# In the head, VectorE rounds the first token block before its wait for the tops, and GpSimd takes the last two rounding operations of each block

## What was changed

The last two operations of `fp8_tokens` (sum, and difference into `xq`) move from VectorE to GpSimd, which is told by a new semaphore `fm0_ready`, and does them for the four blocks in turn. VectorE's call for block 0 moves ahead of its wait for the tops, and that for block 1 from behind `linear_values(1)` to ahead of it.

```diff
@@ GpSimd, after lroot and ahead of normalise(0)
+            for c in range(4):
+                pool.wait_ge(fm0_ready, c + 1)
+                pool.tensor_tensor(fsum0, xs[:, c, :], fm0[:, c, :], ALU.add)
+                pool.drain()
+                pool.tensor_tensor(flat(xq[:, c, :, :]), fsum0, fm0[:, c, :], ALU.subtract)
+                pool.drain().then_inc(xq_ready, 1)
@@ VectorE, fp8_tokens(c)
                 exponents(fm0[:, c, :], xs[:, c, :])
-                dve.drain()
-                dve.tensor_tensor(fsum0, xs[:, c, :], fm0[:, c, :], ALU.add)
-                dve.drain()
-                dve.tensor_tensor(flat(xq[:, c, :, :]), fsum0, fm0[:, c, :], ALU.subtract).then_inc(xq_ready, 1)
-                dve.drain()
+                dve.drain().then_inc(fm0_ready, 1)
@@ VectorE, the head
             dve.drain().then_inc(tops_ready, 1)
+            fp8_tokens(0)
             dve.wait_ge(tops_full, 1)
@@
             linear_values(0)
-            fp8_tokens(0)
+            fp8_tokens(1)
             linear_values(1)
-            fp8_tokens(1)
             split_weights(0, hi_by_scalar=True)
             linear_values(2)
             fp8_tokens(2)
             fp8_tokens(3)
```

More of the change, by code:

```diff
@@ L271, in build @@
         xvar_ready, xrstd_ready, xn_ready = sem("xvar_ready"), sem("xrstd_ready"), sem("xn_ready")
-        xs_ready, xq_ready = sem("xs_ready"), sem("xq_ready")
+        xs_ready, fm0_ready, xq_ready = sem("xs_ready"), sem("fm0_ready"), sem("xq_ready")
         lsquares_ready, lsquares_full, ltop_ready, lroot_ready = [sem(n) for n in ("lsquares_ready", "lsquares_full", "ltop_ready", "lroot_ready")]
```

## The program it belongs to

```python
def _div_clamp_fp8(x, scale):
    y = jnp.clip(x.astype(jnp.float32) / scale, -FP8_MAX, FP8_MAX)
    y = y.astype(jnp.bfloat16).astype(jnp.float32)
    return _fp8_roundtrip(y)

def _fp8_linear_pertensor(x, wq, w_scale, in_scale):
    xq = _div_clamp_fp8(x, in_scale)
    return jnp.einsum('bsi,oi->bso', xq * in_scale, wq) * w_scale
```

```python
k_prime = jax.nn.relu(jnp.einsum('bhnd,fd->bhnf', k, Wkf)) * attention_mask[:, None, :, None]
kv = jnp.einsum('bhnf,bhne->bhfe', k_prime, v)
```

## The kernel as it stood

| | us |
|---|---|
| median of 3 runs | 618.66 (616.21 to 619.35) |
| the profiled execution, its own time | 617.68 |
| its span, slowest core (core 2) | 615.2 |
| spans of the 8 cores | 608.5 to 615.2 |
| TensorE busy | 530.7 (86%) |
| VectorE busy | 417.2 (68%) |
| ScalarE busy | 404.4 (66%) |
| GpSimd busy | 264.0 (43%) |
| mean granted TensorE clock, 8 cores | 0.958 to 0.971 |

### Profiler output for the unedited kernel

How to read it: one execution, slowest core, us unless ns; L and a number is a source line. 1 busy time by engine, 2 the same in 40 slices (tenths; PEclk the granted TensorE clock), 3 DMA queues, 4 the chain that set the end, 5 groups by cost and what they waited for, 6 DMA issues and landing times.

```text
span 615.2 us, 11038 instructions; the slowest of 8 cores (608.5 to 615.2 us)
## 1 busy us (share of the span) xinstructions
PE 530.7 (86%) x3586; PEld 402.0 (65%) x3586; DVE 417.2 (68%) x1214; ACT 404.4 (66%) x792; POOL 264.0 (43%) x465
## 2 busy tenths in 40 slices
PE   1897989989899999999899899999998968787756
PEld 0365868566787777778777678778785857352224
DVE  3856652488679688777778877956757883537963
ACT  2382455467767857866876774785687746588780
POOL 2000145329746826726744864674681211125100
PEclk9995999799999999999999999999998999878998
DMA  8102002000200200200110010010153000000000
GB/s 253 62 2 103 2 12 93 2 2 0 104 1 2 104 1 2 102 1 2 33 73 1 0 36 1 2 36 1 59 190 138 1 1 2 1 1 0 1 0 17
DMA packets 5752, 22.16 MB, mean 36 GB/s; under 512 B 1216, under 2 KB 2368, under 8 KB 4288
## 3 DMA queue, kind: packets, MB, share of 16 engines
q1 hardware_dynamic: 5168, 20.88, 9.8%
q10 hardware_dynamic: 528, 0.59, 0.3%
HBM read 21.21 MB, written 0.26 MB: 35 GB/s over the span
## 4 chain that ended last, share of the span: by engine, by line
issue 27%; PE 23%; ACT 17%; DVE 11%; POOL 7%; POOLq 6%; DVEq 4%; ACTq 3%; DMA 1%; SPq 0%
PE pS L864 9%; PE pM L864 7%; ACT pT_cross L701 4%; POOL kx L465 4%; ACT xp L641 4%; PE pO L864 4%; DVEq L1371 3%; ACTq L644 2%; DVE bnst_k L1357 2%; POOLq L476 2%; POOLq L474 2%; ACT stage L607 2%; ACT nat L579 2%; DVE w16m L1346 1%; PE pT L1155 1%
## 5 line engine op out<-in xcount | busy, mean ns | idle before, releaser
L864 PE MATMUL pO<-pT_cross,v 128*128 128x256 f32 (+3 forms) x442 | 93.2, 362 | 0.0
L455 POOL TENSOR_SCALAR nat<-nat,minus_n,rstd_n 128x128 f32<-128x128 f32 x184 | 85.8, 482 | 4.4 <-issue 4.4
L579 ACT ACTIVATE nat<-pM,gsp 128x256 f32<-128x256 f32 x82 | 36.1, 461 | 68.9 <-PE pM L864 67.1
L864 PEld LDWEIGHTS pO<-pT_cross,v 128*128 128x128 f32 (+1 forms) x442 | 76.1, 191 | 8.0
L864 PE MATMUL pS<-kx,qk 128*128 128x512 f16 (+1 forms) x384 | 71.5, 336 | 7.2 <-POOL kx L465 4.7
L968 PE MATMUL pT<-ident,xp 128*128 128x128 f32 (+1 forms) x480 | 65.3, 275 | 3.5 <-ACT pT_cross L579 2.0
L864 PEld LDWEIGHTS pS<-kx,qk 128*128 128x128 f16 x384 | 35.1, 99 | 44.9 <-POOL kx L465 6.7
L641 ACT ACTIVATE xp<-pS,nmx,expscale 128x1601 f32<-128x1601 f32 x32 | 54.0, 1687 | 13.6 <-DVE nmx L1268 13.5
L1370 DVE TENSOR_REDUCE mx<-pS 128x1 f32<-128x1601 f32 x32 | 58.1, 1815 | 7.1 <-PE pS L864 7.0
L968 PEld LDWEIGHTS pT<-ident,xp 128*128 128x128 f32 (+1 forms) x480 | 54.9, 142 | 6.1 <-issue 2.6
L864 PE MATMUL pM<-w16m,ctx_space 128*128 128x256 f16 (+1 forms) x456 | 56.8, 273 | 1.5 <-ACT stage L607 1.2
(11 more groups left out here) (296 smaller groups left out, 1166.5 us busy)
## 6 DMA issues: line engine op xcount, KB each, us to landing
wraw<-wg SPq DMA_DIRECT2D x8, 1024.0 KB, 6.0
wraw<-wp SPq DMA_DIRECT2D x8, 512.0 KB, 6.5
nat<-factors SPq DMA_DIRECT2D x1, 2048.0 KB, 9.7
nat<-ctx_t SPq DMA_DIRECT2D x2, 800.5 KB, 9.5
w16m<-wsyn SPq DMA_DIRECT2D x1, 1024.0 KB, 6.5
w16m<-wout SPq DMA_DIRECT2D x1, 1024.0 KB, 9.5
stage<-w_small ACTq DMA_DIRECT2D x1, 512.0 KB, 5.6
wraw<-w_small SPq DMA_DIRECT2D x2, 256.0 KB, 10.1
```

What stands on the lines that cost most here:

```text
L455: i = pool.tensor_scalar(rows_[:, r, :], rows_[:, r, :], minus_n[:, r:r + 1], rstd_n[:, r:r + 1], ALU.add, ALU.mult)
L579: return act.activation(o, i, ACT.Copy, scale=scale)
L864: i = pe.matmul(o, a, b, start=first and n == 0, stop=last and n == len(pairs) - 1, skip_group_check=lax)
```

## Forecast, written ahead of the run

TensorE was taken to set the pace of the head after its gap. Up to 2.0 us from the gap and a possible clock gain were put at 2.5 us without a shown sum: 618.66 - 2.5 = 616.2 us, range 611.0 to 619.2.

## Timing with the edit

Slower: a run takes 0.58% more time than it did.

| | before | after |
|---|---|---|
| median, us | 619.25 | 622.03 |
| ratio to before, 95% interval | | 1.0058 (1.003 to 1.0086) |
| the profiled execution, its own time | 617.68 | 622.03 |
| its span, slowest core | 615.2 (core 2) | 619.3 (core 3) |
| mean granted TensorE clock, 8 cores | 0.958 to 0.971 | 0.949 to 0.969 |

In this measurement the change made the kernel slower by 0.6%. (The last row is over the cores of all executions compared; in some executions the cores of a die show a lower clock and the time is longer, and ratios and shares of cores leave these out; its value of before is from a later and longer measurement, in which the median was 619.95.)

A forecast was written before the change was run, and what follows sets the result against it.

The forecast's parts named there:

- The gap: In the head, before TensorE's first product of the split weights: split starts 2.0 us sooner, gap 3.84 to about 1.8 us.
- GpSimd's operations: In the head: the two moved operations take 2.7 us per block; last block ready near 54.5, ahead of its product.
- The clock: TensorE's clock halves in the head's gap; of 11.7 us of work after it, up to about 5.8 us could come back.
- a kept clock: The shorter gap in the head leaves TensorE's clock up, on the slowest core too; held a good third likely.
- only 1 to 2 us are gained: If the clock falls in the head's gap all the same, the earlier start may be spent partly at half clock.
- most of the 2.0 us should reach the end: TensorE sets the pace of the rest of the head, so most of the split's 2.0 us earlier start is kept.
- The rival: Later work moves; clock or a main-loop wait falls worse: 3 us lost against 2, 619.7 us; slower by over 0.5%: 0.09.
- the clock's 5.8 us: Up to half of 11.7 us of half-clock TensorE work after 49.50 in the head, regained if the clock stays up.

## Afterwards

### Why the prediction was wrong

**The gap: right.** The prediction held that VectorE's split of the weights would start 2.0 us sooner, bounded by ScalarE's high parts, and that TensorE's gap before its first product of the split weights would shrink to 1.8 us. It went from 3.84 to 1.80 us on every core, and the split started 2.03 us sooner.

**GpSimd's operations: right in effect, their length was off.** They were put at 2.7 us for a block, by doubling a 128x256 sum of 0.682 us; two of 1.15 us were measured. The last block was ready at 56.7 us on the slowest core, before its product. VectorE was held up behind them, an operation of 0.29 us by up to 1.0 us, but TensorE didn't wait for VectorE there. The Trainium skill (SBUF — State Buffer, "SBUF: two separate sides") says that VectorE and GpSimd share one port pair, which a GpSimd operation, or a VectorE operation in a mode with two ports or with two inputs from SBUF, holds for the whole instruction while the other is blocked; the trace agrees, with 0.29 us alone against 1.22 us beside a GpSimd sum.

**The clock: the step that failed first.** The prediction gave a kept clock a good third, and said that if the clock falls all the same, the sooner restart is spent partly at half clock, "and only 1 to 2 us are gained". The clock fell at this gap on 31 of the 32 cores that were profiled with it. And the prediction took the length of the half clock as given or shorter, so that a smaller gap could not cost. It can. By the records of the granted clock, the first stretch at half clock from this gap on lasted, in number of profiled cores:

| gap | kernels | cores | 3.4 us | 6.8 us | 13.7 us | 20.5 us |
|---|---|---|---|---|---|---|
| 3.85 us | before, changed with the old restart | 16 | 2 | 11 | 3 | 0 |
| 1.8 us | changed (profiled twice), new order alone, changed with a small operation more on VectorE | 32 | 16 | 0 | 7 | 9 |

On one of the 32 cores, counted under 3.4 us, the clock stayed up over the gap and fell 9 us after the restart.

The main cause is this: at the shorter gap the clock still falls, and the half clock that follows is short on half of the cores and 13.7 or 20.5 us long on the other half (16 of 32, against 3 of 16 at the longer gap). The time is that of the slowest of eight cores, and with half of the cores in a long stretch there is nearly always one. The longest stretch grew from 13.7 to 20.5 us; by the half speed of TensorE in it an estimate of its cost is 3.4 us of work, against 2.05 us won. In the traces the time from the first feature product to the product that sums the weight squares (behind the projections of group 0) was 30.4 us on the worst core of before and 31.9 us on the cores of the changed kernel with the longest stretch; on cores with the short stretch it went from 26.6 to 24.6 us.

With TensorE's 1.8 us gap filled by two products that nobody reads, everything else kept, the clock stayed up there and the changed kernel took 615.71 us, 6.3 us less than in the first measurement and 5.8 less than in the second (621.46); the kernel before with its gap filled took 615.36, and the two are the same within their intervals. So with the clock held over the gap the loss is gone. That the move to GpSimd isn't needed for the loss of the gain is shown by the new order without it: 619.75 us (1.0005 of before, 0.9969 to 1.0041) with the same 1.8 us gap and no gain. With the changed kernel's restart put back by one 2 us operation on VectorE the kernel took 618.38 us (0.9979 of before, 0.9946 to 1.0011): the GpSimd sums alone don't make it slower. That run doesn't prove more, as it also took away the longer wait of the next paragraph.

**The second step that failed: "most of the 2.0 us should reach the end".** The prediction held that TensorE has no other gap in the head and sets its pace. In the trace that it read, TensorE also stood 1.5 us, until 81.8, for the rows that GpSimd normalises. This wait became 1.9 us in the changed kernel, and on cores with a long first stretch the clock fell there for another 6.8 to 10.2 us. The cores with 20.5 us had such a second fall with the wait of 1.5 us as well. On the slowest profiled core this later part is what cost the time: its first stretch lasted 13.7 us, no longer than on the slowest core of before, and up to the weight squares it took 28.8 us against 30.4, so it was ahead; from there to the end it took 551.3 us against 547.4. (It also began this work 1.8 us later, and on the eight cores that start varied from 36.6 to 41.6 us.) On all nine profiled cores of the changed kernel with a long first stretch the end came 579.9 to 580.5 us after the first feature product, against 577.9 on the worst core of before; with the 1.8 us gap but the wait of 1.5 us it came after 574.3 to 577.4 on six such cores and after 580.3 on a seventh.

**A cost that was not seen.** VectorE's stream got a stop of 0.24 us ahead of the statistics that GpSimd's normalisation waits for, and TensorE's later wait became 1.9 us instead of 1.5. With a small operation added ahead of the split the stop and the longer wait were gone, and the time was 620.42 us beside 621.46; those two are not told apart by their intervals. The traces show how 0.35 us can cost more than itself: the four cores with 13.7 us of half clock behind the first gap had another 6.8 to 10.2 us behind the later wait of 1.9 us, and the three such cores with the same gap and a later wait of 1.5 us had none there. How much of the 2.8 us (first measurement) or 1.6 us (second) that the changed kernel was slower is this wait's, and how much the first gap's, is not settled: the times with and without the stop are not told apart.

**The rival.** The strongest way to the other side was given as later work moving so that the clock, or a wait in the main loop, falls worse, 3 us lost against 2 gained, 619.7 us. That was the right kind of mechanism, undersized, and slower by over 0.5% had a chance of 0.09. The second measurement, 0.3% slower, comes close to what it gives. The forecast of 2.5 us is also not added up from its terms: the gap gives up to 2.0 us, and a third of the clock's 5.8 us another 1.9. It was argued from one core of one execution, where the time depends on how the clock falls on eight.

**What stays open.** The first measurement gave 1.0058 and a later one of the same kernel 1.0027; the intervals overlap. The share of cores at a low mean clock was 67% and 41%. The length of the stretch goes with the moment at which the clock falls, and that varied from 0.7 to 2.2 us after TensorE had gone idle: with the 1.8 us gap, falls up to 1.30 us after were followed by 13.7 or 20.5 us at half clock, and those from 1.31 us on by 3.4 us, on all 31 cores. No run moved that moment by itself. Why more cores fell early in the first measurement was not tried. The Trainium skill (TensorE: Matmul & The Clock Gate, "Part 1: The HAM clock gate (the "warmup" mystery)") says that the activity window behind the clock is free-running and isn't reset when a kernel starts; the spread between cores with the same work agrees with that.

### What to carry to other kernels

Where TensorE's clock falls in a gap, making the gap shorter need not be a gain: here 2 us less of gap came with a longer half clock on half of the cores. Look at the granted clock of all cores, and at how long it stays at half after the restart. Filling the gap with products that nobody reads was worth 3.9 us on the unchanged kernel and 6.3 us on the changed one, more than the 2 us that the change took off the gap. Even then the change gave nothing at the slowest core (615.71 against 615.36 us), though the median core was 1.8 us sooner. Forecast the slowest of the cores from how all of them spread, and list TensorE's later waits too, as the clock can fall again at each of them.

### What the runs showed of the hardware

- With a gap of 1.8 us the granted clock fell on 31 of the 32 cores profiled with it, in the gap or within 0.5 us behind it.
- After the restart TensorE was busy for 4.92 of 5 us and still had half clock for up to 20.5 us. From one projection to the next (7.8 us at half clock) the largest part of the work there, 3.5 us, is `key_values`, products with 34 columns. Other work in that place was not tried.
- A VectorE operation of 128x512 that took 0.29 us alone took 1.22 to 1.29 us beside a GpSimd sum of 1.15 us.
- One small reduction more on VectorE, with its drain, went with the end of a stop of 0.24 us some 25 to 32 us later in its stream. Why was not found.
